# New unit orders, six weight slots and twenty products without a reader in a mixture-of-experts kernel

## The chip, the cores and the metric

The kernel runs on one core of a Trainium2 chip. The metric is the device time of one execution in microseconds (us); less is better. The core has TensorE (PE, matrix products), VectorE (DVE), ScalarE (ACT), GpSimd (POOL) and SyncE (SP, which here only issues transfers). Each engine takes its instructions in program order and waits on semaphores.

## The reference

`x` holds 4096 tokens of 128 numbers (128 samples of 32 steps); each sample has a subject number. Cut to what is computed:

```python
h = (x - mu) * rsqrt(var + 1e-05) * ln_g + ln_b            # per token
h_norm = (h - h.mean(1)) * rsqrt(h.var(1) + 1e-08)         # per sample, over its 32 steps
hyp = relu(subj_emb[ids] @ hyp_w1 + hyp_b1) @ hyp_w2 + hyp_b2
sty = relu(hyp @ sty_w1 + sty_b1) @ sty_w2 + sty_b2
gamma, beta = split(sty, 2)
h = h_norm * (softplus(gamma) + 1e-08) + beta
gates, idx = top_k(softmax(h @ router_w), 2)               # 2 of 8 experts
combine = scatter(gates / gates.sum(-1), idx)
hid = relu(einsum('nd,edf->nef', h, exp_w1) + exp_b1)      # 128 -> 512
eout = einsum('nef,efd->ned', hid, exp_w2) + exp_b2        # 512 -> 128
out = x + einsum('ned,ne->nd', eout, combine)
```

## The kernel before, in words

**Groups.** The tokens are worked in 8 groups of 512. For group g, DVE takes statistics (unit `st`) and reciprocals (`rs`), ACT the square root (`sd`) and the normalised rows (`za`, L445). PE transposes them (`tr`, L751), DVE centres them over the sample (`ce`, L575 to L577), ACT squares (`sq`, L452), DVE sums (`vt`, L588), ACT takes the root (`sx`), and DVE makes `hT` (`mix`, unit `mx`, L595 to L601). PE then makes the router's logits (`lg`, L761, an output of 8 columns for each of 4 blocks) and turns `hT` back into rows (`bk`, L769), which ACT copies twice into `H` (`rw`, L465). DVE picks two experts for each token (`ch`, L611 to L623), PE counts along the partitions (`ps`, L777 and L778), and DVE derives each token's place in its expert's region of a table in memory (`pl`, L633). A small chain at the start (`hp`, `hs`, `so`, `gm`) makes gamma and beta.

**Scatter.** POOL writes every group's rows into the table with 8 indirect transfers (`sn`, L386), 64 in all. `sn8g` waits for place g.

**Tiles.** After groups 1, 3, 5 and 7 DVE lists the full tiles of 128 rows (`li`). SP waits for the list and for all scatters of the phase, then loads the tiles (L322): 9, 16, 16 and 30 of them, 71 in all. Ahead of the last phase it also writes 8 blocks of filler (L309). For tile i, PE transposes it (`tu`, L793), ACT copies it out (`ev`, L480), PE makes the hidden layer in two halves (`fa`, `fb`, L805, two 128-column blocks each), ACT applies the relu to each half (`ra`, `rb`, L485), PE makes the second product (`sp`, L828), DVE adds the bias (`yb`, L701) and POOL scatters the result (`rt`, L393). DVE also copies the tile's first weights and biases out of `W` into `w1_tile` (`wc`, L692), a ring of 4; a copy waits until the relu of the tile four back has ended. A ring of 24 places holds the results `y`.

**Waits between tiles.** Up to tile 33 there is one PSUM buffer for `tu` and one for the hidden layer: `fa(i)` waits for `ra(i-1)`, `fb(i)` for `rb(i-1)`, `tu(i)` for `ev(i-1)`. From tile 34 (`SHARED`) there are two of each. `sp(i)` waits for `rb(i)` and for `yb(i-2)`, `ra(i)` for `sp(i-2)`, `ev(i)` for `fb(i-2)`.

**End.** When all results are written, SP loads them back, DVE and ACT weigh and add them, and SP writes the output.

**What sets the order.** One hand-held string for each of PE, ACT, DVE and POOL names the units in the order in which the engine takes them. SP's order is written out in code. A product of fp32 operands of full width is two passes in the trace (L805 x8 is one tile's `fa` and `fb`, L828 x8 one `sp`); a transpose is one pass. So a tile is 8 + 8 + 1 = 17 passes of PE.

Of the kernel before, what the change touches and what calls it, by code (L numbers as in the profile page):

```python
# [5 lines left out]
E, FF = 8, 512  # L6
# [30 lines left out]
hp0 hp1 hp2 hp3 tr0 hp4 tr1 lg0 bk0 tr2 bk1 ps0 tr3 lg1 bb0 ps1 bk2 lg2 ps2 bk3 lg3 tr4 ps3 tu0 tu1 fa0 tu2 fb0 fa1 tu3 lg4 fb1 sp0  # L37
fa2 bk4 fb2 sp1 tu4 fa3 tr5 fb3 sp2 tu5 fa4 sp3 fb4 tu6 ps4 fa5 sp4 fb5 tu7 fa6 fb6 sp5 tu8 fa7 sp6 fb7 fa8 fb8 sp7 tu9 sp8 tu10
fa9 lg5 fb9 tu11 bk5 fa10 tr6 fb10 sp9 tu12 fa11 ps5 fb11 sp10 tu13 fa12 sp11 fb12 tu14 fa13 fb13 sp12 tu15 fa14 sp13 fb14 tu16
tr7 fa15 tu17 lg6 fb15 sp14 fa16 sp15 fb16 tu18 bk6 fa17 sp16 fb17 tu19 ps6 fa18 tu20 fb18 sp17 fa19 sp18 fb19 tu21 fa20 fb20 sp19  # L40
# [65 lines left out]
def conditional_moe_kernel(nc, x, ids, ln_g, ln_b, subj_emb, hyp_w1, hyp_b1, hyp_w2, hyp_b2,  # L106
# [5 lines left out]
    with ctx:  # L112
# [166 lines left out]
        def _(sp):  # L279
# [14 lines left out]
            for g in range(3, GROUPS):  # L294
                load_x(g)
# [566 lines left out]
```

## Time and profile before

| | us |
|---|---|
| median of 3 runs (238.46 to 241.52) | 238.81 |
| the profiled execution | 241.23 |
| its span, first to last instruction | 239.5 |
| PE busy | 180.1 (75%) |
| ACT / DVE / POOL busy | 142.1 / 141.9 / 138.5 |

The page divides the span into 40 equal slices (6 us each) with the busy share of each engine in tenths. It also has the chain of work that ended last, groups of instructions by line with their mean durations, and waits by pair of engines. The timeline gives the start of an instruction, its duration and, in brackets, the engine's idle time before it with what ended that.

### The profile page before, as it was taken

To read this page: it belongs to the slowest core of one execution; us is meant where nothing else is said; L and a number is where in the kernel's file an instruction comes from. 1 tells how busy PE (TensorE), PEld (TensorE's weight loads), DVE (VectorE), ACT (ScalarE), POOL (GpSimd) and SP (SyncE) were. 2 spreads that over 40 slices of the span, in tenths; PEclk is the share of its full clock that TensorE was granted. 3 is DMA by queue.
4 is the path that set the end of the run, shared out by engine and by line. 5 is a ranking of instruction groups with operands and counts; after the bars stand their busy time and mean duration, and the time that the engine had idled before them with its cause. 6 is when DMAs were issued, how large, how long until landed. Compare 5 with 4: busy or idle time off the path is not lost.

```text
span 239.5 us, 5353 instructions
## 1 busy us (share of the span) xinstructions
PE 180.1 (75%) x1380; PEld 170.0 (71%) x1380; DVE 141.9 (59%) x599; ACT 142.1 (59%) x472; POOL 138.5 (58%) x155
## 2 busy tenths in 40 slices
PE   2616715537999998999998999999999999990000
PEld 1415605536999888998998989999999999980000
DVE  3899579877678787887568333333333333210795
ACT  2876421135667788777597666666666666640790
POOL 4000277777755776777767777777777763542000
PEclk9999999999999999999999999999999999997555
DMA  4799911125114611115521133655111111003995
GB/s 125 233 342 309 249 56 46 57 71 132 55 44 115 145 58 45 48 55 129 130 63 61 46 115 105 163 143 152 47 51 39 41 41 34 28 22 96 342 391 223
DMA packets 29483, 27.82 MB, mean 116 GB/s; under 512 B 5825, under 2 KB 22275, under 8 KB 29454
## 3 DMA queue, kind: packets, MB, share of 16 engines
q1 hardware_dynamic: 24590, 18.82, 28.3%
q0 software_dynamic: 4320, 8.43, 10.4%
q8 instruction: 13, 0.21, 0.4%
q10 hardware_dynamic: 544, 0.22, 0.4%
q14 instruction: 16, 0.13, 0.2%
HBM read 15.94 MB, written 11.97 MB: 117 GB/s over the span
## 4 chain that ended last, share of the span: by engine, by line
PE 60%; DVE 18%; ACT 7%; issue 5%; DMA 4%; SPq 3%; DVEq 0%; POOL 0%; POOLq 0%; ACTq 0%
PE ps L828 27%; PE ps L805 25%; ACT z L445 3%; PE ps L793 3%; DVE X L712 3%; ACT hid L485 3%; PE ps L761 2%; DMA W<-results 2%; DVE vz L588 2%; DMA X<-in_x_dram 2%; DVE zc L577 1%; DVE X L715 1%; PE ps L769 1%; DVE zsum L575 1%; PE ps L751 1%
## 5 line engine op out<-in xcount | busy, mean ns | idle before, releaser
L485 ACT ACTIVATE hid<-ps,w_tile 128x128 f32<-128x128 f32 x284 | 89.3, 373 | 42.5 <-PE ps L805 32.4
L386 POOL DMA_INDIRECT rows<-H,place x64 | 63.8, 998 | 48.7 <-DVE place L633 30.7
L393 POOL DMA_INDIRECT results<-y,tile_in x71 | 71.8, 1012 | 29.2 <-issue 17.4
L805 PE MATMUL ps<-xT,w_tile 128*128 128x128 f32 x568 | 86.0, 284 | 1.8 <-ACT hid L485 1.8
L828 PE MATMUL ps<-W,hid 128*128 x568 | 78.4, 282 | 0.8 <-ACT hid L485 0.6
L805 PEld LDWEIGHTS ps<-xT,w_tile 128*128 128x128 f32 x568 | 75.3, 197 | 3.7 <-ACT hid L485 2.6
L828 PEld LDWEIGHTS ps<-W,hid 128*128 128x128 f32 x568 | 69.8, 194 | 3.5 <-issue 1.7
L692 DVE COPY w_tile<-W 128x516 f32 x71 | 31.6, 447 | 43.5 <-ACT hid L485 41.9
L701 DVE TENSOR_TENSOR y<-ps,W 128x128 f32<-128x128 f32 x71 | 20.3, 286 | 29.3 <-PE ps L828 28.9
L480 ACT ACTIVATE xT<-ps 128x128 f32<-128x128 f32 x71 | 20.1, 283 | 4.1 <-PE ps L793 2.7
L793 PE MATMUL ps<-ident,tile_in 128*128 128x128 f32 x71 | 19.8, 283 | 2.8 <-ACT xT L480 1.4
L761 PEld LDWEIGHTS ps<-w_router,hT 128*128 128x128 f32 x64 | 11.9, 278 | 7.1 <-issue 6.4
L761 PE MATMUL ps<-w_router,hT 128*128 128x8 f32 x64 | 11.9, 314 | 6.1 <-DVE hT L601 6.0
L465 ACT ACTIVATE H<-ps 128x512 f32<-128x512 f32 x16 | 8.7, 601 | 12.5 <-PE ps L769 12.5
L504 ACT ACTIVATE W<-W,gate 128x128 f32<-128x128 f32 x32 | 10.2, 390 | 9.9 <-DMA W<-results 9.7
L445 ACT ACTIVATE z<-X,mrstd,rstd 128x128 f32<-128x128 f32 x32 | 13.1, 483 | 2.0 <-DVE mrstd L563 1.9
L712 DVE SCALAR_TENSOR_TENSOR X<-W,gate,X 128x128 f32<-128x128 f32 x32 | 9.1, 345 | 6.6 <-DMA W<-results 6.6
L793 PEld LDWEIGHTS ps<-ident,tile_in 128*128 128x128 f32 x71 | 10.3, 146 | 3.4 <-ACT xT L480 1.9
L751 PE MATMUL ps<-ident,z 128*128 128x128 f32 x32 | 7.3, 372 | 5.4 <-ACT z L445 4.2
L777 PE MATMUL ps<-run,lower 128*128 128x8 f32 x16 | 3.3, 281 | 9.3 <-DVE run L623 9.3
L777 PEld LDWEIGHTS ps<-run,lower 128*128 128x128 f32 x16 | 3.3, 257 | 9.8 <-DVE run L623 9.8
L751 PEld LDWEIGHTS ps<-ident,z 128*128 128x128 f32 x32 | 5.0, 192 | 6.9 <-issue 5.5
(124 smaller groups left out, 142.1 us busy)
## 6 DMA issues: line engine op xcount, KB each, us to landing
tile_in<-rows SPq DMA_DIRECT2D x71, 64.5 KB, 2.6
W<-results SPq DMA_DIRECT2D x16, 256.0 KB, 5.2
X<-in_x_dram SPq DMA_DIRECT2D x8, 256.0 KB, 4.1
W<-in_L_cond_exp_w_dram SPq DMA_DIRECT2D x1, 2048.0 KB, 11.8
W<-in_L_cond_exp_w_dram SPq DMA_DIRECT2D x8, 256.0 KB, 5.0
out_dram<-X SPq DMA_DIRECT2D x8, 256.0 KB, 4.4
results<-y,tile_in POOLq DMA_INDIRECT x71, 2.3
rows<-H,place POOLq DMA_INDIRECT x64, 2.4
```

The costliest lines, as they stand in the source:

```text
L386: pool.indirect_dma_start(out=rows[:, :], out_offset=bass.IndirectOffsetOnAxis(ap=place[:, g, k, i:i + 1], axis=0), in_=H[:, k, g, i, :], ...
L393: pool.indirect_dma_start(out=results[:, :], out_offset=bass.IndirectOffsetOnAxis(ap=tile_in[:, i, D:D + 1].bitcast(i32), axis=0), in_=y[: ...
L445: last = act.activation(z[:, g % 2, i, :], X[:, g, i, :], ACT.Identity, scale=rstd[:, g, i:i + 1], bias=mrstd[:, g, i:i + 1])
L480: act.activation(xT[:, i % 2, :], pX(i), ACT.Copy).then_inc(x_sb, 1)
L485: last = act.activation(hid[:, i % 2, c, :], pHid(i, c), ACT.Relu, bias=w1_tile[:, i % 4, FF + c:FF + c + 1])
L692: V.tensor_copy(w1_tile[:, i % 4, :], W[:, bass.ds(at_expert[i + LEAD], FF + FC)]).then_inc(w1_sb, 1)
L701: V.tensor_tensor(y[:, i % Y_RING, :], pY(i), W[:, bass.ds(w + B2_AT, D)], ALU.add).then_inc(y_sb, 1)
L712: last = V.scalar_tensor_tensor(X[:, g, i, :], back[1][:, g, i, :], gate[:, 1, GT * g + i:GT * g + i + 1], X[:, g, i, :], ALU.mult, ALU.add)
L761: last = mm(pL[:, E * i:E * (i + 1)], hT[:, g % 2, P * i:P * (i + 1)], w_router[:, :], start=True, stop=True)
L793: nc.tensor.transpose(pX(i), tile_in[:, i, 0:D], ident[:, :]).then_inc(x_ps, 1)
L805: last = mm(pHid(i, c), w1_tile[:, i % 4, c * P:(c + 1) * P], xT[:, i % 2, :], start=True, stop=True)
L828: last = mm(pY(i), hid[:, i % 2, c, :], W[:, bass.ds(w + (W2_AT + c * D), D)], start=(c == 0), stop=(c == FC - 1))
```

## The change

1. The four order strings are new. What moves where is shown below for three places.
2. `w1_tile` gets 6 places (W_RING) where it had 4, so a `wc` waits for the relu of the tile six back.
3. Twenty products of `ident` with `ident` (unit `kw`) go into the PSUM place of `y`; nothing reads them. They stand on PE as 5, 5, 1 and 9, all ahead of tile 0.
4. SP issues the transfer of the raw first biases right after the x of group 3, ahead of groups 4 to 7. It stood behind the first weights. `bb0`, the unit that turns them, moves up on PE and ACT.
5. POOL: 32 scatters, 6 results, 16 scatters, 2 results, 8 scatters, 6 results, 8 scatters, 57 results. Before: 40, 5, 8, 5, 8, 4, 8, 57.

```diff
 PE_ORDER = """
-hp0 hp1 hp2 hp3 tr0 hp4 tr1 lg0 bk0 tr2 bk1 ps0 tr3 lg1 bb0 ps1 bk2 lg2 ps2 bk3 lg3 tr4 ps3 tu0 tu1 fa0 tu2 fb0 fa1 tu3 lg4 fb1 sp0
+hp0 hp1 hp2 hp3 tr0 hp4 tr1 bb0 lg0 bk0 tr2 ps0 bk1 lg1 tr3 ps1 kw5 tr4 lg2 bk2 kw5 ps2 kw1 bk3 lg3 kw9 tu0 ps3 fa0 fb0 tu1 tr5
...
 ACT_ORDER = """
-hs1 sd0 hs2 sd1 za0 hs3 tb0 za1 so0 sq0 tb1 sd2 sd3 sd4 sx0 sq1 sx1 za2 za3 rw0 rw1 bb0 sq2 sx2 sq3 rw2 sx3 rw3 za4 sq4 sx4 ev0 sd5
+hs1 sd0 hs2 sd1 za0 hs3 za1 tb0 sq0 so0 tb1 sx0 sd2 sd3 bb0 sq1 za2 rw0 za3 sx1 sd4 rw1 sq2 za4 sd5 za5 sx2 sq3 sx3 rw2 rw3 ev0
...
 DVE_ORDER = """
-oh0 hs0 st0 st1 rs0 st2 rs1 st3 ce0 st4 gm0 vt0 ce1 mx0 vt1 rs2 rs3 mx1 ch0 ce2 pl0 vt2 ce3 ch1 mx2 pl1 vt3 li0 ch2 mx3 pl2 wc0
+oh0 hs0 st0 st1 rs0 rs1 st2 ce0 st3 vt0 gm0 mx0 ce1 rs2 rs3 ch0 vt1 st4 pl0 mx1 ce2 rs4 st5 ch1 rs5 vt2 pl1 ce3 mx2 vt3 li0 ch2
...
-Y_RING, IN_RING = 24, 16
+Y_RING, IN_RING, W_RING = 24, 16, 6
...
-            for g in range(3, GROUPS):
+            load_x(3)
+            sp.dma_start(b1raw[:, :], exp_b1.rearrange("e (c p) -> (e c) p", p=P)).then_inc(b1_in, 16)
+            for g in range(4, GROUPS):
                 load_x(g)
...
-                if i >= 4:
-                    dve.wait_ge(hid_sb, 2 * i - 6)
-                V.tensor_copy(w1_tile[:, i % 4, :], W[:, bass.ds(at_expert[i + LEAD], FF + FC)]).then_inc(w1_sb, 1)
+                if i >= W_RING:
+                    dve.wait_ge(hid_sb, 2 * (i - W_RING) + 2)
+                V.tensor_copy(w1_tile[:, i % W_RING, :], W[:, bass.ds(at_expert[i + LEAD], FF + FC)]).then_inc(w1_sb, 1)
...
+            def keep_warm(n):
+
+                for _ in range(n):
+                    mm(pY(0), ident[:, :], ident[:, :], start=True, stop=True)
```

On DVE, early in the program, from the router's choice of group 0 to the places of group 0. Before, with the second `hT` ahead and a centring (L575 to L577) in between:

```order
L595 RECIPROCAL A<-sdt 128x16
L596 TENSOR_TENSOR A<-A,GG 128x16
L600 TENSOR_TENSOR hT<-zc,A 128x512
L601 TENSOR_TENSOR hT<-hT,betaT 128x512
L611 COPY L<-ps 128x32
...
L623 SCALAR_TENSOR_TENSOR run<-again,M 128x32
L575 TENSOR_REDUCE zsum<-ps 128x16
L576 TENSOR_SCALAR zsum<-zsum 128x16
L577 TENSOR_TENSOR zc<-ps,zsum 128x512
L628 TENSOR_TENSOR base<-ps,base 128x16
...
L633 TENSOR_REDUCE place<-prod 128x8
```

The same place after the change:

```order
L612 COPY L<-ps 128x32
...
L624 SCALAR_TENSOR_TENSOR run<-again,M 128x32
L589 TENSOR_REDUCE vz<-sq 128x16
L590 TENSOR_SCALAR vt<-vz,g 128x16
L555 BN_STATS stats<-X 128x6 x4
L558 BN_AGGR mv<-stats 128x2 x4
L629 TENSOR_TENSOR base<-ps,base 128x16
...
L634 TENSOR_REDUCE place<-prod 128x8
L596 RECIPROCAL A<-sdt 128x16
```

The `hT` of group 1 and the centring of group 2 now stand behind `place` of group 0; the statistics of group 4, which stood far ahead, stand in front of it.

On PE, around the transpose of tile 0 (L793 before, L794 after; L838 are the new products). Before:

```order
L769 MATMUL ps<-ident,hT 128x128 x4
L761 MATMUL ps<-w_router,hT 128x8 x4
L751 MATMUL ps<-ident,z 128x128 x4
L777 MATMUL ps<-run,lower 128x8
L778 MATMUL ps<-run,ones 128x8
L793 MATMUL ps<-ident,tile_in 128x128 x2
L805 MATMUL ps<-xT,w_tile 128x128 x2
L793 MATMUL ps<-ident,tile_in 128x128
L805 MATMUL ps<-xT,w_tile 128x128 x4
```

After:

```order
L770 MATMUL ps<-ident,hT 128x128 x4
L762 MATMUL ps<-w_router,hT 128x8 x4
L838 MATMUL ps<-ident 128x128 x9
L794 MATMUL ps<-ident,tile_in 128x128
L778 MATMUL ps<-run,lower 128x8
L779 MATMUL ps<-run,ones 128x8
L806 MATMUL ps<-xT,w_tile 128x128 x4
L794 MATMUL ps<-ident,tile_in 128x128
L752 MATMUL ps<-ident,z 128x128 x4
```

Nine new products stand directly ahead of the first tile, and the counting of group 3 directly behind its transpose.

On PE, among the last twenty tiles. Before, two forms alternate: one tile's halves around the second product of the tile before it, the next tile's two halves in one piece right ahead of the second product:

```order
L805 MATMUL ps<-xT,w_tile 128x128 x2
L793 MATMUL ps<-ident,tile_in 128x128
L805 MATMUL ps<-xT,w_tile 128x128 x4
L828 ISA
L828 MATMUL ps<-W,hid 128x128
...
L805 MATMUL ps<-xT,w_tile 128x128 x2
L793 MATMUL ps<-ident,tile_in 128x128
L828 ISA
```

After, one form: both halves of tile i, the transpose of tile i+2, the second product of tile i-1:

```order
L806 MATMUL ps<-xT,w_tile 128x128 x4
L794 MATMUL ps<-ident,tile_in 128x128
L829 ISA
L829 MATMUL ps<-W,hid 128x128
...
L806 MATMUL ps<-xT,w_tile 128x128 x4
```

A tile's second product now always has the next tile's whole first product between itself and its own first product. This form begins at about tile 5. Also, the counting of group 4 (`ps4`) stood behind `tu6` and now stands behind `tu9`.

## Rows read from the trace of the kernel before

**Rows 1.** The page: busy tenths of PE and POOL in 40 slices, granted clock.

```profile
PE   2616715537999998999998999999999999990000
POOL 4000277777755776777767777777777763542000
PEclk9999999999999999999999999999999999997555
```

**Rows 2.** The page: chain of work that ended last, by engine.

```profile
PE 60%; DVE 18%; ACT 7%; issue 5%; DMA 4%; SPq 3%; DVEq 0%; POOL 0%; POOLq 0%; ACTq 0%
```

**Rows 3.** Timeline, 12 to 46 us: start us, duration us, engine, line, what.

```profile
12.81 0.86 DVE L554 BATCH_NORM_STATS2 stats<-X 128x6 f32<-128x128 f32 x4
21.30 0.25 DVE L595 RECIPROCAL A<-sdt 128x16 f32<-128x16 f32 x1
23.12 0.18 DVE L611 COPY L<-ps 128x32 f32<-128x32 f32 x1
25.15 0.67 DVE L575 TENSOR_REDUCE zsum<-ps 128x16 f32<-128x512 f32 x1
27.14 0.18 DVE L628 TENSOR_TENSOR base<-ps,base 128x16 f32<-128x16 f32 x1 [0.38 <-PE ps L778]
28.39 1.16 POOL L386 DMA_INDIRECT rows<-H,place  x1 [24.63 <-DVE place L633]
31.05 0.69 DVE L588 TENSOR_REDUCE vz<-sq 128x16 f32<-128x512 f32 x1 [2.96 <-ACT sq L452]
44.76 0.69 DVE L601 TENSOR_TENSOR hT<-hT,betaT 128x512 f32<-128x512 f32 x1
```

**Rows 4.** Timeline, 48 to 72 us: first tile, and two costs of the same group.

```profile
51.16 5.25 SPq L322 DMA_DIRECT2D tile_in<-rows  x9
53.98 0.45 PE L793 MATMUL ps<-ident,tile_in 128*128 128x128 f32 x1 [1.37 <-DMA tile_in<-rows]
59.28 1.72 PE L761 MATMUL ps<-w_router,hT 128*128 128x8 f32 x8
61.84 1.92 PE L828 MATMUL ps<-W,hid 128*128 x8
65.51 1.06 PE L828 MATMUL ps<-W,hid 128*128 x8
```

**Rows 5.** Timeline of PE: second product of tile 8, and the last two.

```profile
79.85 1.15 PE L828 MATMUL ps<-W,hid 128*128 x8
213.08 2.05 PE L828 MATMUL ps<-W,hid 128*128 x16 [0.17 <-issue]
```

**Rows 6.** Chain of work that ended last, 143 to 150 us: start, duration, what.

```profile
144.67 0.89 PE ps L805 x8
145.56 1.06 PE ps L828 x8
```

**Rows 7.** Timeline of POOL: starts of scatters and of result writes.

```profile
68.85 0.96 POOL L386 DMA_INDIRECT rows<-H,place  x1 [0.30 <-issue]
73.47 0.96 POOL L386 DMA_INDIRECT rows<-H,place  x1 [3.66 <-DVE place L633]
133.45 1.14 POOL L386 DMA_INDIRECT rows<-H,place  x1 [0.31 <-issue]
134.89 1.00 POOL L393 DMA_INDIRECT results<-y,tile_in  x1 [0.30 <-issue]
170.87 1.06 POOL L393 DMA_INDIRECT results<-y,tile_in  x1 [0.30 <-issue]
172.24 0.98 POOL L393 DMA_INDIRECT results<-y,tile_in  x1 [0.30 <-issue]
193.31 1.00 POOL L393 DMA_INDIRECT results<-y,tile_in  x1 [0.30 <-issue]
216.30 0.98 POOL L393 DMA_INDIRECT results<-y,tile_in  x1 [0.30 <-issue]
```

**Rows 8.** Timeline of SP's queue: the last phase's tiles.

```profile
147.18 18.42 SPq L322 DMA_DIRECT2D tile_in<-rows  x30
```

More of the change, by code:

```diff
@@ new lines @@
+sp0 tu2 fa1 fb1 tu3 fa2 sp1 fb2 fa3 tu4 fb3 sp2 fa4 tu5 fb4 tu6 sp3 fa5 fb5 tu7 sp4 fa6 bk4 fb6 lg4 tu8 sp5 fa7 sp6 fb7 fa8 fb8
+sp7 sp8 tu9 ps4 tu10 fa9 bk5 fb9 lg5 tu11 fa10 fb10 tu12 sp9 fa11 fb11 tu13 sp10 ps5 tr6 fa12 fb12 tu14 sp11 fa13 fb13 tu15 sp12
+fa14 fb14 tu16 sp13 fa15 fb15 tu17 sp14 fa16 fb16 tu18 sp15 lg6 bk6 fa17 fb17 tu19 tr7 sp16 fa18 fb18 tu20 sp17 ps6 fa19 fb19 tu21
+sp18 fa20 fb20 tu22 sp19 fa21 fb21 tu23 sp20 fa22 fb22 tu24 sp21 fa23 fb23 tu25 sp22 fa24 fb24 tu26 sp23 bk7 sp24 fa25 fb25 tu27
@@ new lines @@
+lg7 fa26 fb26 tu28 sp25 fa27 ps7 fb27 tu29 sp26 fa28 fb28 tu30 sp27 fa29 fb29 tu31 sp28 fa30 fb30 tu32 sp29 fa31 fb31 tu33 sp30
+fa32 fb32 tu34 sp31 fa33 fb33 tu35 sp32 fa34 fb34 tu36 sp33 fa35 fb35 tu37 sp34 fa36 fb36 tu38 sp35 fa37 fb37 tu39 sp36 fa38 fb38
+tu40 sp37 fa39 fb39 tu41 sp38 fa40 fb40 tu42 sp39 fa41 fb41 sp40 tu43 fa42 fb42 tu44 sp41 fa43 fb43 tu45 sp42 fa44 fb44 tu46 sp43
+fa45 fb45 tu47 sp44 fa46 fb46 tu48 sp45 fa47 fb47 tu49 sp46 fa48 fb48 tu50 sp47 fa49 fb49 tu51 sp48 fa50 fb50 tu52 sp49 fa51 fb51
@@ new lines @@
+rb23 ev25 ra24 rb24 ev26 rw7 ra25 rb25 ev27 ra26 rb26 ev28 ra27 rb27 ev29 ra28 rb28 ev30 ra29 rb29 ev31 ra30 rb30 ev32 ge0 ra31
+rb31 ev33 ra32 rb32 ev34 ra33 rb33 ev35 ra34 rb34 ev36 ra35 rb35 ev37 ra36 rb36 ev38 ra37 rb37 ev39 ra38 rb38 ev40 ra39 rb39 ev41
+ra40 rb40 ev42 ra41 rb41 ev43 ra42 rb42 ev44 ra43 rb43 ev45 ra44 rb44 ev46 ra45 rb45 ev47 ra46 rb46 ev48 ra47 rb47 ev49 ra48 rb48
+ev50 ra49 rb49 ev51 ra50 rb50 ev52 ra51 rb51 ev53 ra52 rb52 ev54 ra53 rb53 ev55 ra54 rb54 ev56 ra55 rb55 ev57 ra56 rb56 ev58 ra57
@@ L71 @@
+yb26 wc31 yb27 wc32 ga0 yb28 wc33 yb29 wc34 gb0 yb30 wc35 yb31 wc36 yb32 wc37 yb33 wc38 yb34 wc39 yb35 wc40 yb36 wc41 yb37 wc42
+yb38 wc43 yb39 wc44 yb40 wc45 yb41 wc46 yb42 wc47 yb43 wc48 yb44 wc49 yb45 wc50 yb46 wc51 yb47 wc52 yb48 wc53 yb49 wc54 yb50 wc55
+yb51 wc56 yb52 wc57 yb53 wc58 yb54 wc59 yb55 wc60 yb56 wc61 yb57 wc62 yb58 wc63 yb59 wc64 yb60 wc65 yb61 wc66 yb62 wc67 yb63 wc68
+yb64 wc69 yb65 wc70 yb66 yb67 yb68 yb69 yb70
 """
@@ L209, in conditional_moe_kernel @@
         tile_in = sb("tile_in", [P, NT, ROW])
[L210 removed]
+        w1_tile = sb("w1_tile", [P, W_RING, FF + FC])
         xT = sb("xT", [P, 2, P])
@@ L484, in relu @@
                 for c in (2 * half, 2 * half + 1):
-                    last = act.activation(hid[:, i % 2, c, :], pHid(i, c), ACT.Relu, bias=w1_tile[:, i % 4, FF + c:FF + c + 1])
+                    last = act.activation(hid[:, i % 2, c, :], pHid(i, c), ACT.Relu, bias=w1_tile[:, i % W_RING, FF + c:FF + c + 1])
                 last.then_inc(hid_sb, 1)
@@ L804, in first_product @@
                 for c in (2 * half, 2 * half + 1):
-                    last = mm(pHid(i, c), w1_tile[:, i % 4, c * P:(c + 1) * P], xT[:, i % 2, :], start=True, stop=True)
+                    last = mm(pHid(i, c), w1_tile[:, i % W_RING, c * P:(c + 1) * P], xT[:, i % 2, :], start=True, stop=True)
                 last.then_inc(hid_ps, 1)
@@ L832, in second_product @@
                     experts_of(i + 1)
-            do = {"hp": style, "tr": turn_z, "lg": logits, "bk": turn_back, "ps": positions, "bb": turn_biases, "tu": turn_rows,
+            def keep_warm(n):
+                for _ in range(n):
+                    mm(pY(0), ident[:, :], ident[:, :], start=True, stop=True)
+            do = {"hp": style, "kw": keep_warm, "tr": turn_z, "lg": logits, "bk": turn_back, "ps": positions, "bb": turn_biases, "tu": turn_rows,
                   "fa": lambda i: first_product(i, 0), "fb": lambda i: first_product(i, 1), "sp": second_product}
```

44 lines of the change are left out of this document (13 added, 31 removed).

## The prediction

> **What bounds the kernel now.** I read the page's slices first. PE is busy in the first nine slices by fits, at 9 tenths or more from slice 10 to 35, and idle in the last four [rows 1]; the chain that ended last is 60% PE and 18% DVE [rows 2]. So there are three stages. The reader is to see for each what ends last.
>
> Up to 54 us the way is a relay. The first scatter leaves POOL at 28.39, right after DVE's place of group 0; 16 scatters later SP loads tiles, at 51.16, and tile 0 is turned at 53.98 [rows 3, 4]. The transfers and POOL's queue set this; PE mostly waits.
>
> From 54 to 215.1 us (213.08 + 2.05) PE is the bound [rows 5]. Eight passes back to back take 0.89 us in the chain, so a pass is 0.111 [rows 6]. The work ahead of the last product of tile 8 is about 177 passes, and the rest 1109: 62 tiles of 17, less one transpose, plus the units of groups 4 to 7 that remain (56).
>
> After 215.1 comes the final gathering. The last result is issued at 216.30 [rows 7]; neither the gathering nor what it waits for changes, so I move it as a block.
>
> POOL is the near bound. Its result writes start every 1.33 us from 134.89 to 193.31 (45 of them, so 58.42/44), without waiting; only the last twelve have slack [rows 7]. So POOL caught up with PE just 20 us before the end, and a PE that gets much faster meets it.
>
> **The change part by part.**
>
> *First scatter.* Ahead of place 0, DVE no longer makes the second `hT` (21.30 to 23.12, 1.82 us) nor the third centring (25.15 to 27.14, of which 0.38 is a wait: 1.61), and that wait goes too, as PE's count no longer stands behind other work. The statistics of one group come in: 0.86 and their aggregation, about 1.3 together [rows 3]. So 1.82 + 1.61 + 0.38 - 1.3 = 2.5 us earlier, and tile 0 can be turned at 51.5 where it was 53.98. Bounds: 2.1 without the wait, 3.0 if the first centring also starts sooner. `bb0` moves into PE and ACT queues that wait for DVE there; the transfer of its operand pushes the x of groups 4 to 7 and the weights back by about one issue, and they are used more than 10 us later. I cost both at nothing; uncovered, they would be under 1 us.
>
> *The 20 products.* Passes are at two paces: one second product takes 1.92 us at 61.84 (0.24 a pass) and 1.06 at 65.51 [rows 4]. The page's granted clock reads 9 (90% or more of 2.4 GHz) from the start and the lower level (1.2 GHz) only in the tail [rows 1]; the durations say that PE was at the lower pace until about 64, and I go by them. A product is 0.48 us at that pace. The first eleven (5.3 us) lie where PE waits for DVE. The nine start behind the fourth logits. Before, `hT` of group 3 ended at 45.45. New, DVE is 2.5 earlier at place 0, has the two moved units (3.4), one more statistics (1.3) and two pairs of reciprocals (0.7) to do, and a 2.96 us wait for a square is filled by them [rows 3]: 45.45 - 2.5 + 3.4 + 1.3 + 0.7 - 3.0 = 45.4. Turning back is half of a logit group, the logits 1.72 [rows 4]: 48.2 to 49. Nine products end at 52.6 to 53.3. So tile 0 is turned at 53.3, 1.8 later than its data allow: the products give back most of the 2.5.
>
> What they may buy is the pace. Before, PE worked nearly without a gap from 57.1 to 64 before it rose, 7 us, part of it the 8-column logits. New, it is busy from about 46 with only small gaps, full-width products from 49. I take the rise at 55. Before, tile work from 57.1 to 64 ran at half pace: about 3.5 us lost. That is the most there is to win here; the least is nothing.
>
> The Trainium skill ("TensorE: Matmul & The Clock Gate", part 1, "What's actually happening") says that the ramp penalty is below 1% of a typical kernel's span and not worth modelling; by it this term would be under 2.4 us and the 1.8 us delay would eat nearly all of it.
>
> *Tiles 0 to 8.* Before, from 53.98 to 80.84, 26.9 us. New: a start of 3.2 us until the first second product (turn, copy out, two halves, two relus), then about 155 passes at 0.111, 17.2 us, and 2 us for the single buffers' waits among the first tiles: 22.4. From 53.3 this is 75.7 instead of 80.84, 5.1 earlier. Tile 9's data do not hold it: the 32nd scatter moves from 68.85 to 66.4 [rows 7].
>
> *The rest.* Ideal: 1109 x 0.111 = 123.1 us. Before it took 215.1 - 80.9 = 134.2, so 11.1 are lost to waits. Part of this is visible in the chain: the second product behind two whole halves takes 1.06 instead of 0.89 [rows 6], once per two tiles, since its second relu has only just been released. With the new form a second product has 8 foreign passes and a transpose (1.0 us) ahead of it; this 0.17 goes away 18 times over the last 36 tiles, 3.1 us. Among tiles 9 to 34 waits of this sort also occur; ACT's normalising and row copies and its table load stay. I take 6.5 us of loss for the whole: 8.0 less 1.5. Bounds: 3 (only table load, normalising and tail) and 11.1 (all waits reappear elsewhere).
>
> *Six weight slots.* DVE waits long for relus before its copies, but PE never waits for a copy as far as the page shows; nothing from this term. It allows the new order more than it pays.
>
> *POOL and the last phase.* `ps4` now stands behind `tu9`, so place 4 is known at 75.7 + 0.5 + 1.0 = 77.2. Scatter 33 started at 73.47 after 3.66 us of idling [rows 7]; now six results fill that time, and it starts at 77.5. Behind it stand all other scatters and 65 results. At 1.305 per scatter (68.85 - 28.39 over 31), the last scatter starts at 77.5 + 31 x 1.305 + 8 x 1.33 = 128.6, where it was 133.45: 4.9 earlier. The last phase's loads then start at 142.3 instead of 147.18 [rows 8], and tile 41 lands 2.8 later (as 51.16 to 53.98 [rows 4]), at 145.1. PE wants it after 583 of the 1109 passes: 75.7 + 64.7 + 3.5 = 143.9. So a wait of 1.2 us is new; what is late next is nothing, since loads come every 0.6 us.
>
> *Sum.* PE ends at 75.7 + 123.1 + 6.5 + 1.2 = 206.5 instead of 215.1: 8.6 us. POOL's last result could start at 77.5 + 32 x 1.305 + 64 x 1.33 = 204.4, just before PE needs it (207.7). The profiled execution took 241.23 with a span of 239.5; taking 8.6 off the median of 238.81 gives 230.2.
>
> **The rivals.**
>
> *A, forecast:* 226.5 to 233.9.
>
> *B, the new form saves nothing:* ACT takes strictly copy-out, relu, relu, and every group's normalising stalls it; the loss stays 11.1. PE ends at 211.1 and the time is 234.8, within 2%. For it: ACT is 142 us busy on the same work. Against it: between tiles ACT needs about 1.5 us of the 1.89 a tile takes PE.
>
> *C, the pace rises no sooner than before* (64): the nine products cost their 1.8 and buy nothing. 3.5 worse: 233.7, on the border.
>
> *D, POOL decides:* place 4 comes some us later (tile 9 or its chain is late) and all that stands behind moves with it. Above 3 us of lateness each us costs one. A second way: a result write takes 1.06 us where DVE's weight copy runs beside it and 0.98 where not [rows 7]; if all 57 overlap, 57 x 0.03 over the mean, 1.9 us, still under PE's end. So 230 to 234. On this the Trainium skill ("DMA: Bandwidth & Descriptors", "SWDGE vs HWDGE vs iDMA") says that VectorE's two-port modes lock GpSimd out of writing descriptors; the trace agrees, with 0.08 us a time.
>
> *E, slower:* place 4 so late that POOL's queue ends the kernel. 2% slower is 4.8 us, a last result at 221.1; POOL needs 126.9 us from scatter 33, so place 4 would have to come at 94, 17 us late. That takes a stall of all first tiles, such as ACT's one-file order holding each of nine tiles by 2 us. Time then 244.
>
> *F, better:* no new wait and a loss of only 3: PE would end at 201.8, but POOL's last result at 204.4, 11.9 before 216.30, caps it at 226.9; with the first scatter 0.5 earlier and all behind it, and POOL's pitch at its best, 225.
>
> **How the numbers follow.** A 0.56, B 0.12, C 0.08, D 0.11, E 0.04, F 0.09. Within 2% (233.9 to 243.6, about what a measurement can tell from no change) lie B, half of C and a third of D: 0.12 + 0.04 + 0.04 = 0.20, and I take 0.19; slower 0.04; faster 0.77. The range must reach from F to past B: 225 to 236. A alone is 226.5 to 233.9.
>
> **What would show it.** First scatter at 25.4 to 26.3. The nine products at about 49 to 53, tile 0's transpose right behind them. A second product at 1.06 us already before 60. Tile 9's transpose near 75, scatter 33 near 77.5 with little idling before it. Tile 41's transpose with a short wait on its load near 145. Two tiles of the last thirty in 3.8 us instead of 3.95. PE's end near 206.5. The forecast fails if DVE's chain before place 0 is not shorter, if the pace stays low into the sixties, or if PE shows waits on relus of 0.2 us a tile.

## The result, and the profile after

| | before | changed |
|---|---|---|
| median, us | 240.14 (4 runs, 238.46 to 241.52) | 229.77 (4 runs, 228.54 to 230.55) |
| ratio to before, 95% interval | | 0.957 (0.947 to 0.966) |
| profiled execution / its span | 241.23 / 239.5 | 228.54 / 226.8 |
| start of the last result write | 216.30 | 203.98 |

The changed kernel is 4.3% faster: 10.4 us between the medians. The two profiled executions differ by more, 12.7 us, since the one of before is slower than its median and the one after is the fastest of its four. Two differences have to be explained, then: that of the medians, and how the profiled one splits.

The page of the changed kernel, the three slice rows that answer [rows 1] (tenths busy of PE and POOL in 40 slices, here of 5.7 us, and the granted clock in tenths), and its chain by engine, which answers [rows 2]:

```profile
PE   2536478799999999999999896999999999980000
POOL 5000477777777777777777777777777777551000
PEclk9999999958999999999999999999999999996555
```

```profile
PE 52%; DVE 24%; DMA 7%; issue 6%; POOL 4%; SPq 4%; ACT 2%; DVEq 0%; POOLq 0%; ACTq 0%
```

Counted from 1, PE is dense from slice 9 on where it was from slice 11 (the prediction's "slice 10 to 35" counts from 0), with one dip (the 6 in slice 25). The granted clock shows something that before did not: it dips in slices 9 and 10, at 46 to 52 us, although PE is busier there than before.

The timeline of the changed kernel, start us, duration us, engine, line, what, in brackets the idle time ahead and what ended it. First the relay up to the first tiles, which answers [rows 3, 4]:

```profile
25.28 1.16 POOL L387 DMA_INDIRECT rows<-H,place  x1 [21.52 <-DVE place L634]
...
47.56 4.85 SPq L323 DMA_DIRECT2D tile_in<-rows  x9
```

```profile
44.68 0.63 PE L770 MATMUL ps<-ident,hT 128*128 128x128 f32 x4 [0.96 <-DVE hT L602]
...
46.94 4.19 PE L838 MATMUL ps<-ident 128*128 128x128 f32 x18
50.92 0.42 PE L794 MATMUL ps<-ident,tile_in 128*128 128x128 f32 x1
51.85 1.49 PE L806 MATMUL ps<-xT,w_tile 128*128 128x128 f32 x8
...
54.27 1.15 PE L829 MATMUL ps<-W,hid 128*128 x8 [0.39 <-ACT hid L486]
```

The first scatter starts 3.1 us earlier, the first loads 3.6 earlier, tile 0 is turned 3.1 earlier. The nine products (18 passes, 4.19 us) stand right ahead of it and have no idle time behind them. The second product of tile 0 is recorded with 1.15 us for its eight passes at 54.27, where before it took 1.92 at 61.84.

POOL, SP's queue and PE around the phases, which answer [rows 5, 7, 8]:

```profile
75.67 0.96 POOL L387 DMA_INDIRECT rows<-H,place  x1 [0.65 <-DVE place L634]
...
126.34 0.98 POOL L387 DMA_INDIRECT rows<-H,place  x1 [0.30 <-issue]
...
203.98 0.98 POOL L394 DMA_INDIRECT results<-y,tile_in  x1 [0.34 <-DVE y L702]
```

```profile
129.50 8.54 SPq L310 DMA_DIRECT2D rows<-filling  x8
139.89 18.35 SPq L323 DMA_DIRECT2D tile_in<-rows  x30
```

```profile
73.77 0.27 PE L794 MATMUL ps<-ident,tile_in 128*128 128x128 f32 x1
...
141.95 0.30 PE L794 MATMUL ps<-ident,tile_in 128*128 128x128 f32 x1 [2.23 <-DMA tile_in<-rows]
...
202.05 1.15 PE L829 MATMUL ps<-W,hid 128*128 x8 [0.17 <-issue]
```

Tile 9 is turned at 73.77, scatter 33 starts at 75.67 with 0.65 us of idling before it where there were 3.66, and the last scatter at 126.34 where it was 133.45. The 2.23 us in front of tile 41 (the dip of slice 25) are new: its data have not landed. PE ends at 202.05 + 1.15 = 203.2, 11.9 earlier.

The chain of work that ended last, 149.9 to 151.9 us, which answers [rows 6]:

```profile
149.91 0.11 PE ps L794
150.02 0.89 PE ps L829 x8
150.91 0.89 PE ps L806 x8
151.81 0.11 PE ps L794
```

Every tile now takes 1.90 us (151.81 - 149.91), two take 3.8, and the 1.06 of [rows 6] is gone.

### The profile page after: what moved, and what is told of

Same layout as the page of the kernel before. It is cut to its first block, busy times and chain, and to the rows that moved or that the text cites. A ratio compares the mean times of both kernels' runs of the same rounds, so it can differ in the third digit from the quotient of the medians.

```text
span 226.8 us, 5433 instructions
## 1 busy us (share of the span) xinstructions
PE 178.8 (79%) x1420; PEld 171.5 (76%) x1420; DVE 141.7 (62%) x599; ACT 139.6 (62%) x472; POOL 138.2 (61%) x155
## 4 chain that ended last, share of the span: by engine, by line
PE 52%; DVE 24%; DMA 7%; issue 6%; POOL 4%; SPq 4%; ACT 2%; DVEq 0%; POOLq 0%; ACTq 0%
PE ps L829 22%; PE ps L806 21%; DVE X L713 3%; POOL rows L387 3%; PE ps L794 3%; PE ps L762 3%; PE ps L838 2%; DVE X L716 2%; SPq L309 2%; DMA X<-in_x_dram 2%; DVE ix L617 1%; DVE stats L555 1%; DMA W<-results 1%; SPq L310 1%; POOL results L394 1%
## 5 line engine op out<-in xcount | busy, mean ns | idle before, releaser
L486 ACT ACTIVATE hid<-ps,w_tile 128x128 f32<-128x128 f32 x284 | 81.8, 368 | 38.3 <-PE ps L806 36.1
L806 PE MATMUL ps<-xT,w_tile 128*128 128x128 f32 x568 | 77.4, 277 | 1.3 <-ACT hid L486 0.7
L829 PE MATMUL ps<-W,hid 128*128 x568 | 75.7, 276 | 0.7 <-ACT hid L486 0.4
L806 PEld LDWEIGHTS ps<-xT,w_tile 128*128 128x128 f32 x568 | 70.1, 193 | 2.3 <-issue 1.7
L829 PEld LDWEIGHTS ps<-W,hid 128*128 128x128 f32 x568 | 69.0, 192 | 1.8 <-issue 1.6
L481 ACT ACTIVATE xT<-ps 128x128 f32<-128x128 f32 x71 | 20.8, 292 | 10.4 <-PE ps L794 10.4
L794 PE MATMUL ps<-ident,tile_in 128*128 128x128 f32 x71 | 19.7, 278 | 2.3 <-DMA tile_in<-rows 2.2
L762 PEld LDWEIGHTS ps<-w_router,hT 128*128 128x128 f32 x64 | 10.8, 255 | 5.9 <-issue 5.5
L762 PE MATMUL ps<-w_router,hT 128*128 128x8 f32 x64 | 10.9, 297 | 5.2 <-DVE hT L602 5.1
L794 PEld LDWEIGHTS ps<-ident,tile_in 128*128 128x128 f32 x71 | 10.4, 146 | 2.6 <-issue 2.4
L770 PE MATMUL ps<-ident,hT 128*128 128x128 f32 x32 | 6.3, 333 | 4.3 <-DVE hT L602 4.3
L838 PE MATMUL ps<-ident 128*128 128x128 f32 x40 | 9.5, 423 | 0.0
L838 PEld LDWEIGHTS ps<-ident 128*128 128x128 f32 x40 | 8.8, 326 | 0.0
```

The lines of the kernel that those rows point to most:

```text
L481: act.activation(xT[:, i % 2, :], pX(i), ACT.Copy).then_inc(x_sb, 1)
L486: last = act.activation(hid[:, i % 2, c, :], pHid(i, c), ACT.Relu, bias=w1_tile[:, i % W_RING, FF + c:FF + c + 1])
L762: last = mm(pL[:, E * i:E * (i + 1)], hT[:, g % 2, P * i:P * (i + 1)], w_router[:, :], start=True, stop=True)
L794: nc.tensor.transpose(pX(i), tile_in[:, i, 0:D], ident[:, :]).then_inc(x_ps, 1)
L806: last = mm(pHid(i, c), w1_tile[:, i % W_RING, c * P:(c + 1) * P], xT[:, i % 2, :], start=True, stop=True)
L829: last = mm(pY(i), hid[:, i % 2, c, :], W[:, bass.ds(w + (W2_AT + c * D), D)], start=(c == 0), stop=(c == FC - 1))
```

## The experiments

All ratios are to the kernel before in the same set of runs, with the 95% interval. The kernel before took 239.3, 240.2 and 241.3 us (medians) in the three sets, so times of different sets are compared by their ratios. A gain in us behind a ratio is the ratio's share of 240 us; where the medians say something clearly different, both are given. No experiment leaves out a part of the computation; the products taken out or put in have no reader.

### The changed kernel again, and without the twenty products

> The changed kernel again, as the measure for the three beside it. Expected 229 to 230 us and a ratio near 0.957. The time at which TensorE's passes go from 0.24 to 0.11 us was 52 us in the first profile; the theory that executions differ mainly by this moment expects each us of delay to cost half a us, so runs spread over some 2 us with lower mean granted clocks in the longer ones.

229.42 us profiled, median 230.17, ratio 0.960 (0.954 to 0.965): the first measurement holds. The six executions spread over 2.2 us (228.98 to 231.16), as expected, but their mean granted clocks don't follow: the three shorter ones have 0.952, 0.938 and 0.932, the three longer ones 0.946, 0.947 and 0.945. So the theory that the moment of the rise makes the spread found no support here. It isn't refuted either, since the record counts the low start as full clock (last section).

```diff
 PE_ORDER = """
-... lg1 tr3 ps1 kw5 tr4 lg2 bk2 kw5 ps2 kw1 bk3 lg3 kw9 tu0 ps3 fa0
+... lg1 tr3 ps1 tr4 lg2 bk2 ps2 bk3 lg3 tu0 ps3 fa0
```

> The changed kernel without the twenty products of ident with ident. Theory: they bring the faster pace forward. Without them tile 0 is turned a little earlier (at its data, near 50.1 instead of 50.9), but tiles 0 to 2 run at 0.24 us a pass until 57 to 60; the last product of tile 8 ends 1.5 to 3 us later than 73.8, and the kernel takes 1 to 2.5 us more than the changed one in the same job. Rival (the pace rises with the tiles' own work just as well, and the nine products only delay): equal or 0.5 to 1 us less.

Measured: 230.59, ratio 0.960 (0.955 to 0.966), the same as with them: the rival's case, not the 1 to 2.5 us of the theory. Its timeline of PE:

```profile
49.84 0.45 PE L794 MATMUL ps<-ident,tile_in 128*128 128x128 f32 x1 [2.44 <-DMA tile_in<-rows]
...
51.19 2.05 PE L806 MATMUL ps<-xT,w_tile 128*128 128x128 f32 x8
...
54.10 1.78 PE L829 MATMUL ps<-W,hid 128*128 x8
...
55.82 1.06 PE L806 MATMUL ps<-xT,w_tile 128*128 128x128 f32 x8
```

Tile 0 is turned 1.1 us earlier (49.84, not 50.92), the first products run at the slow pace (2.05 for 8 passes), and the pace rises at about 55.5 by the tiles' own work. By tile 9 the two are level: 74.20 without, 74.12 with (the repeated run). So in this set the products buy about what they cost.

Why they buy so little, the windows of the changed kernel show. Columns: the stretch and its length, busy time and instructions of PE, PEld, DVE, ACT and POOL, granted clock, DMA share, GB/s:

```profile
44.00:48.00 4.00, 3.17 (x17) 2.96 (x18) 3.21 (x10) 1.09 (x2) 3.09 (x4) 0.72 0.15 49
48.00:52.00 4.00, 4.00 (x21) 4.00 (x21) 3.66 (x21) 0.28 (x1) 3.09 (x4) 0.50 0.58 140
52.00:56.00 4.00, 3.61 (x28) 3.38 (x29) 3.52 (x21) 2.10 (x7) 3.08 (x4) 0.93 0.42 110
```

The clock rose at the end of the second five products (at 44.68 four transposes take 0.63 us) and fell again, to 1.2 GHz from about 46 to 52 (granted 0.50). The nine products run wholly at the low level (4.19 us for 18 passes), and at about 52.5, 1.6 us behind them, the high one is back. In the repeated run it had fallen before these transposes, not behind them:

```profile
44.61 1.08 PE L770 MATMUL ps<-ident,hT 128*128 128x128 f32 x4 [0.42 <-DVE hT L602]
```

So the eleven early products lift the clock in both traces, and the lift is gone before tile 0. What is won against 55.5 is three microseconds at double pace. The first tiles have waits of their own in that stretch (0.39, 0.31 and 0.16 us between 54 and 60), which probably hide part of it, and 1.1 of it goes for the products themselves.

### The products in the old order

```diff
 PE_ORDER = """
-... lg1 bb0 ps1 bk2 lg2 ps2 bk3 lg3 tr4 ps3 tu0 tu1 fa0
+... lg1 bb0 ps1 kw5 bk2 lg2 kw5 ps2 kw1 bk3 lg3 tr4 ps3 kw9 tu0 tu1 fa0
```

> The kernel before with the twenty products at the like places (5, 5, 1, and 9 directly ahead of tile 0's transpose). Theory: the pace rises during or right behind the nine products, near 53 to 56 instead of 64, and the products end near the time at which tile 0 lands, so 2 to 4 us less. Rival (they delay the first tile by up to 2 us and the old tile order cannot use the pace in the first tiles): within 1 us of no change.

Measured: 238.81 (11 runs, 238.13 to 239.50), ratio 0.993 (0.990 to 0.996): 1.8 us faster (1.4 between the medians), a little under the 2 to 4 expected. Tile 0 is turned 2.3 later and the pace has risen by then:

```profile
52.29 4.19 PE L837 MATMUL ps<-ident 128*128 128x128 f32 x18
56.27 0.37 PE L793 MATMUL ps<-ident,tile_in 128*128 128x128 f32 x1
...
60.63 1.06 PE L828 MATMUL ps<-W,hid 128*128 x8
```

So the products bring the rise forward here, from about 64 to 56.5. The times say more than the trace: the 22 runs of before in that set lie in two groups, 239.1 to 239.8 and 240.6 to 243.0, and the 11 with products all lie within 1.4 us. That the upper group of before is the one in which the pace rises late fits this and the next experiment's two traces. It wasn't shown run by run: the mean granted clocks of both groups are the same (0.954 to 0.957), and no execution of the lower group was profiled.

### The new order of the first groups alone

The new strings of PE, ACT and DVE up to the logits, rows and places of groups 2 and 3, and SP's earlier transfer of the biases; from tile 0 on the old order, no products.

```diff
 PE_ORDER = """
-hp0 hp1 hp2 hp3 tr0 hp4 tr1 lg0 bk0 tr2 bk1 ps0 tr3 lg1 bb0 ps1 bk2 lg2 ps2 bk3 lg3 tr4 ps3 tu0 tu1 fa0
+hp0 hp1 hp2 hp3 tr0 hp4 tr1 bb0 lg0 bk0 tr2 ps0 bk1 lg1 tr3 ps1 tr4 lg2 bk2 ps2 bk3 lg3 ps3 tu0 tu1 fa0
```

> The kernel before with the new orders up to the fourth logits on TensorE, the fourth row copies on ScalarE and the third places on VectorE, and the new order of input transfers; no extra products, everything later as before. Theory: the relay gains 3 us: first scatter near 25.3 instead of 28.4, tile 0 turned near 50.5 instead of 54.0; since TensorE bounds the rest, the whole kernel gains 2 to 3.5 us. Rival (the gain is given back at the first tiles, where ScalarE's old order still waits, or at place 4): under 1 us.

Measured: 236.69, ratio 0.987 (0.981 to 0.993): 3.2 us faster, as the theory had it, with an interval of 1.7 to 4.7 (four executions at 235.9 to 236.8, two at 239.2 and 239.4). Tile 0 is turned at 50.82, 3.2 earlier. Its profiled execution is one of the four; there the pace rises at about 57.5. In the trace of a kernel with the same beginning (the one with the new tail too, below) it rises at about 61. Second products of PE, of this kernel and then of that one:

```profile
58.60 1.06 PE L829 MATMUL ps<-W,hid 128*128 x8
```

```profile
59.47 1.90 PE L829 MATMUL ps<-W,hid 128*128 x8
```

The instructions ahead of both are the same and within 0.15 us of each other. So the moment of the rise differs by 3 us or more from one execution to the next. The Trainium skill ("TensorE: Matmul & The Clock Gate", "What's actually happening") says that this moment is variable from run to run; the two traces agree, with 3.7 us between them.

### The new form of the last tiles alone

From tile 36 on the new strings of PE, ACT and DVE.

```diff
 PE_ORDER = """
-... tu38 fa36 fb36 sp35 fa37 tu39 sp36 fb37 tu40 fa38 fb38 sp37 ...
+... fa36 fb36 tu38 sp35 fa37 fb37 tu39 sp36 fa38 fb38 tu40 sp37 ...
```

> The kernel before with the new orders of TensorE, ScalarE and VectorE from tile 36 on alone. Theory: the wait of 0.17 us on the second relu, once per two tiles, goes away: two tiles take 3.79 us instead of 3.96 from about 144 us on, and the kernel takes 2.5 to 3.1 us less. Rival (GpSimd's result writes are what TensorE meets at the end): it caught up at 195 us, so at most 1.5 us less.

Measured: 237.44, ratio 0.983 (0.978 to 0.988): 4.1 us faster by the ratio, 2.7 between the medians, 3.6 by the profiled executions (span 235.9), with 2.5 to 3.1 expected. The traces show what of the 3.6 is the form: from tile 36's transpose to the end of PE it is 73.3 us before (141.8 to 215.1) and 70.4 here (141.5 to 211.9), so 2.9. Another 0.3 was won ahead of tile 36, where the kernels are the same, and 0.4 between PE's end and the last result. The form itself shows in PE's timeline:

```profile
148.03 1.06 PE L805 MATMUL ps<-xT,w_tile 128*128 128x128 f32 x8
148.93 0.27 PE L793 MATMUL ps<-ident,tile_in 128*128 128x128 f32 x1
149.04 1.06 PE L828 MATMUL ps<-W,hid 128*128 x8
149.93 1.06 PE L805 MATMUL ps<-xT,w_tile 128*128 128x128 f32 x8
```

1.90 us a tile (149.93 - 148.03), with nothing else changed. PE was already 99.9% busy in this stretch before (55.94 us of 56 from 144 to 200), so busy time could not have told: the waits sat inside the modelled length of the second product. The count of matrix instructions tells: 483 in those 56 us before, 503 in this kernel.

### Both, and what they leave

> The kernel before with the new start and the new tail together, the old order between and on GpSimd, no products. Alone the start brought 1.3% (3.2 us) and the tail 1.7% (4.1 us). Theory (they lie in different stretches, both on TensorE's path): the sum, 2.8 to 3.2% or about 7 us less than before. Rival (the tail's gain meets GpSimd's queue once the start is also early, or tile 41's data): less than 5.5 us.

Measured: 235.04, ratio 0.974 (0.967 to 0.981), 6.3 us faster, where the two alone make 3.0% together and this makes 2.6% (the theory had 7 us, the rival less than 5.5). The intervals overlap, so it doesn't tell full addition from some loss. Its trace is the ruler for the rest. Up to the end of tile 8 (two parts of PE's timeline):

```profile
53.51 0.47 PE L794 MATMUL ps<-ident,tile_in 128*128 128x128 f32 x1 [2.31 <-ACT xT L481]
53.78 1.06 PE L806 MATMUL ps<-xT,w_tile 128*128 128x128 f32 x4
...
76.88 1.15 PE L829 MATMUL ps<-W,hid 128*128 x8
```

Here the old order of the first tiles shows a fault that I hadn't priced: `tu1` stands ahead of `fa0`, and with a single buffer it waits 2.31 us for ACT's copy of tile 0, while `fa0` could go. The new order has `fa0` directly behind `tu0` and the count: at 51.19 without products, 2.6 earlier than 53.78. Some 0.9 of that is another move: `tu0` itself stood behind the count of group 3 (50.76 here, 49.84 in front of it). Tile 8 ends at 78.0 here and at 73.9 in the changed kernel, 4.1 earlier; 76.3 in the kernel with only the new start, whose pace rose early. So 2.4 to 4.1 us is what the order of the first tiles brings together with the products, and 1.9 to 3.6 without them (74.4). No run changed that order alone.

### POOL's order

The string of the one kernel put into the other.

```diff
 POOL_ORDER = """
-... sn31 sn32 ... sn39 rt0 ... rt4 sn40 ... sn47 rt5 ... rt9 sn48 ...
+... sn31 rt0 ... rt5 sn32 ... sn47 rt6 rt7 sn48 ...
```

> The kernel before with the new order of GpSimd alone: six results between scatter 32 and 33, and 2 instead of 5 between the scatters of groups 5 and 6. Place 4 is known at 73.4 there, so the six results fill a wait of 3.7 us but last 8: scatter 33 starts near 78 instead of 73.5, later waits of 1 us each close part of it. Theory: the last scatter starts 1 to 3 us later, tile 41's data pass TensorE's need and hold it by up to 2 us: the kernel takes 0 to 2 us more. Rival (the new queue order is itself a gain): 1 us less or better.

Measured: 241.15 (12 runs), ratio 1.000 (0.996 to 1.004): nothing gained, nothing lost. The last scatter starts 2.1 us later (135.56), as expected, and POOL idles 2.45 and 4.79 us for places, but the expected wait in front of tile 41 isn't in the trace: in the old order PE wants that tile late enough.

> The changed kernel with GpSimd's order of before: 40 scatters ahead of the first result. There, scatter 33 waits for place 4, which stands behind tile 9's transpose, while the results of tiles 0 to 5 are ready. Theory: GpSimd idles some 8 us from 67 on (place 4 is known at 75.4), the last scatter starts 5 to 6 us later than 126.3, tile 41's data hold TensorE by about 8 us instead of 2.5, and the kernel takes 5 to 7 us more than the changed one. Rival (the new queue order is neutral, as it was in the kernel before): within 1 us.

Measured: 238.34, ratio 0.988 (0.981 to 0.995), against 0.960 for the changed kernel: about 7 us worse (8.2 between the medians of the two sets), and 10.4 by the spans of the two profiles (238.0 and 227.6). The old string loses much in the new kernel:

```profile
75.83 0.96 POOL L387 DMA_INDIRECT rows<-H,place  x1 [8.77 <-DVE place L634]
```

```profile
150.09 0.45 PE L794 MATMUL ps<-ident,tile_in 128*128 128x128 f32 x1 [10.23 <-DMA tile_in<-rows]
150.33 2.06 PE L829 MATMUL ps<-W,hid 128*128 x8
152.18 1.92 PE L806 MATMUL ps<-xT,w_tile 128*128 128x128 f32 x8
154.10 1.69 PE L829 MATMUL ps<-W,hid 128*128 x8
155.63 1.06 PE L806 MATMUL ps<-xT,w_tile 128*128 128x128 f32 x8
```

With scatter 33 held for a place that the new order makes late, POOL idles 8.77 us with results to write, all later scatters shift, and the last phase's tiles come 10 us too late. On top, the clock falls during the wait: PE's 25 passes from 150.33 to 155.63 take 5.3 us where 2.8 is the pace, about 2.5 us more. So the new POOL order gains nothing by itself and is a condition of the rest.

### Four places for the copied weights

```diff
-Y_RING, IN_RING, W_RING = 24, 16, 6
+Y_RING, IN_RING, W_RING = 24, 16, 4
```

`wc4` moves from ahead of `ch3` to ahead of `yb0` on DVE, since it has to wait for a relu now.

> The changed kernel with four places for copied weights instead of six; the fifth copy, which would wait for a tile not yet begun, moves behind the second list. Theory: the places bring nothing by themselves, TensorE never waits for a copy: within 0.5 us of the changed kernel. Rival (the new order lives on the six places): copies that stand ahead of result additions on VectorE now wait for relus of later tiles and hold the additions; TensorE waits for y, 0.1 us a tile or more, 5 us and up in all.

Measured: 231.44, ratio 0.966 (0.960 to 0.970), 1.3 us above the repeated changed kernel, more than the 0.5 expected, with intervals that overlap. The trace doesn't show the cost at the copies but here:

```profile
142.19 0.45 PE L794 MATMUL ps<-ident,tile_in 128*128 128x128 f32 x1 [2.86 <-DMA tile_in<-rows]
142.43 2.06 PE L829 MATMUL ps<-W,hid 128*128 x8
144.28 1.62 PE L806 MATMUL ps<-xT,w_tile 128*128 128x128 f32 x8
145.85 1.06 PE L829 MATMUL ps<-W,hid 128*128 x8
```

The wait for tile 41, 2.86 us here, 2.57 and 2.23 in the two traces of the changed kernel, was followed by a fallen clock in this one alone. The windows of 142 to 144, of this kernel and of the repeated changed one:

```profile
142.00:144.00 2.00, 1.81 (x8) 1.77 (x9) 0.00 (x0) 0.28 (x1) 1.70 (x2) 0.51 0.64 173
```

```profile
142.00:144.00 2.00, 1.44 (x11) 1.36 (x12) 0.00 (x0) 0.28 (x1) 1.39 (x3) 1.00 0.53 142
```

That is worth 1.6 us, and the spans of the two traces differ by only 1.1 (228.7 and 227.6), so this trace needs no cost of the places. Whether it also explains the medians needs a kernel without the wait; that is the next one.

### The filler ahead of the wait for the scatters

SP writes 8 blocks of filler between the last scatter and the last phase's loads, 8.5 us of issuing, though the filler only needs the list. It goes ahead of the wait:

```diff
+                if p == PHASES - 1:
+                    fill()
                 for g in range(LISTED[p - 1] + 1 if p else 0, LISTED[p] + 1):
                     sp.wait_ge(sent[g], 16 * TOPK * GT)
                 if p == PHASES - 1:
-                    fill()
                     sp.wait_ge(filled, 16 * (E + 1))
```

> The changed kernel, but SyncE issues the eight filler transfers of the last phase before it waits for the last scatters, not after. Theory: the last phase's loads are held by 8.5 us of filler issue behind the last scatter (loads from 139.9); with the fillers ahead they start near 130 to 132, TensorE's wait of 2.2 us for tile 41 goes, and the kernel takes 2 to 2.4 us less. Rival (GpSimd's queue is right behind TensorE): its last result cannot come earlier, gain under 0.5 us.

Measured: 225.89 (225.67 to 226.94), ratio 0.942 (0.937 to 0.947), 4.3 us faster than the changed kernel, where 2 to 2.4 were expected.

```profile
123.69 8.74 SPq L310 DMA_DIRECT2D rows<-filling  x8
134.38 19.00 SPq L323 DMA_DIRECT2D tile_in<-rows  x30
```

```profile
139.33 0.27 PE L795 MATMUL ps<-ident,tile_in 128*128 128x128 f32 x1
...
199.21 1.15 PE L830 MATMUL ps<-W,hid 128*128 x8 [0.17 <-issue]
```

```profile
201.15 0.98 POOL L395 DMA_INDIRECT results<-y,tile_in  x1 [0.33 <-DVE y L703]
```

The loads start 5.5 us earlier and tile 41 is turned without a wait. POOL has no pause of over 0.35 us left between scatter 33 and the last result, where the changed kernel had six of 0.6 to 1.0 us behind 193: it is now level with PE, and a faster PE alone would gain little more. The spans differ by 3.3 us (227.6 - 224.3), of which the wait is 2.6. That the medians differ by 4.3 fits executions in which the wait also drops the clock, as in the trace above; it was not shown for those runs. This version beats both kernels, at 5.8% under before. And it is the clean base on which to ask the two open questions again:

> The fillers ahead of the last wait, and without the twenty products. In the traces of the changed kernel with and without them the last product of tile 8 ended at the same time (74.1 and 74.2), as the first tiles are held by their own waits. Theory: the products are worth nothing: within 0.5 us of the kernel with early fillers (225.9). Rival (they win where nothing later hides it): 1 us more.

Measured: 226.88, ratio 0.942 (0.936 to 0.947), against 0.942 with the products, but in another set. Inside its own set there is a kernel with the products, the next one: it took 226.13, 0.75 less. The traces lean the same way: without products the pace rises at 57.0 and tile 9 is turned at 74.68, with them at 73.55 and 73.89. So the products are worth between nothing and 1 us in the new order, and these runs don't settle how much.

> The fillers ahead of the last wait, with four places for copied weights. With late fillers four places took 1.3 us more, and in that trace the wait for tile 41 (2.9 us) was followed by 3.5 us of passes at the slow pace, worth 1.6 us. Theory (the places themselves cost nothing; the wait drops the clock in some executions): with the wait gone, within 0.4 us of six places with early fillers. Rival (the copies hold result additions): again 1.2 us more.

Measured: 226.13, ratio 0.940 (0.934 to 0.945), not slower than with six (225.89 in the other set). So the places themselves cost nothing. The 1.3 us of the four places goes with the wait for tile 41, by its trace through the clock.

## Why the prediction was right or wrong, point by point

The forecast was 230.2 us within 225 to 236, from a gain of 8.6. The medians came at 229.77 and 230.17, gains of 10.4 and 9.1. The end came out nearly as forecast, the steps less so: the profiled pair gained 11.9 on PE. That the time is met within half a microsecond is luck in part: I took 8.6 off 238.81, a base 1.3 below the median that four executions gave, and the gain was 0.5 to 1.8 larger.

**First scatter: too small.** Forecast 2.5 us earlier, measured 3.1 (28.39 to 25.28), just outside the bounds that I gave (2.1 to 3.0). The wrong term is the 1.3 us of statistics that "come in": in the old order they stood ahead of place 0 too, only earlier (they are the 12.81 of [rows 3]). So 3.8 us go out (1.82 + 1.61 + 0.38) and nothing comes in. The missing 0.7 is nearly all DVE's waits among the first centrings: 1.27 us for PE's transpose ahead of the first one and 0.16 for x, where before it was 0.55 and 0.23 for x. The loads moved 3.6. The new start alone, as experiment, moves tile 0 by 3.2 and the time by 3.2, so by the middle of its interval (1.7 to 4.7) this term passes whole to the end.

**Where the nine products stand: 2 us off.** I put them at 49 to 53.3; they ran from 46.94 to 51.0. DVE's `hT` of group 3 was done at 44.68 where I had 45.4, and turning back and the logits took 2.3 us together where the range went up to 3.6. So they gave back 1.1 us, not 1.8. Their length (4.0 us until tile 0's turn, for 4.3) was right.

**The pace: right as an event, wrong as a gain.** I forecast the rise at 55 and it came at 52.5. But I compared with before's 64 and put the whole difference down to the products. That is the step that failed. In the new order the pace rises at 55.5 and 57.0 without them (two traces) and between 49.9 and 53.2 with them (six traces), so most of the way from 64 is the new orders' own. Which of their moves does it stays open. The place of `tu1` is a candidate: it keeps PE idle behind tile 0's turn, 1.39 us before and 2.3 with the new start. But no run moved it alone, and with it in its old place the rise still came at 57.5 and 61.2 once the start was new. In the old order the products are worth 1.8 us. The rule of the Trainium skill ("TensorE: Matmul & The Clock Gate", "What's actually happening") that I set against this term, a ramp penalty below 1% of the span, fits what the products bring: up to 1 us here (0.4%), 1.8 there (0.7%).

**Tiles 0 to 8: the duration right, the start too late.** Forecast 22.4 us from tile 0's turn, measured 23.0 (50.92 to 73.9). Against before 7.1 us are gained here (81.0 to 73.9) where I had 5.1. By the traces of the experiments 3.0 of them are the new start (78.0 with it) and 4.1 the order of the first tiles, with the products and the moment of the rise in it.

**The rest: right in sum, its split mis-sized.** From tile 8 to the end of PE I had 123.1 + 6.5 + 1.2 = 130.8 us; measured 203.2 - 73.9 = 129.3. The wait for tile 41 is 2.2 to 2.6, not 1.2: PE wanted it at 139.7 (4.2 earlier than forecast) and its data came at 141.95 (3.1 earlier). The loss beside it is 4.0, not 6.5. The new form on the last 35 tiles alone saves PE 2.9 us in the trace, close to my 0.17 us eighteen times (3.1). And between tiles 9 and 35 the waits went almost entirely: the trace of before lists ten of 0.16 to 0.58 us between 84 and 144 us, together 2.9, and that of the changed kernel two, 0.18 and 0.59, between 74 and 140. From 84 to 140 PE carries out 485 matrix instructions where it had 449. I had granted this stretch 1.5 (the 8.0 less 1.5); the instructions say about 4, and no run changed it alone.

**Six places: right.** Nothing, as the kernel without the wait for tile 41 shows.

**POOL and the last phase: right in mechanism.** Scatter 33 at 75.67 and the last at 126.34 where I had 77.5 and 128.6, both early by the 1.8 of tile 8 and a little. POOL's last result stayed 0.8 us behind PE's end. What I said of it only in part: with the old string, the changed kernel loses about 7 us. In a sum of gains this edit stands at nothing; it is what all the others stand on.

**The sum, as it came.** By the profiled pair, at the last result's start, 12.3 us: 3.0 the new start, 4.1 the order of the first tiles (its share of luck in the pace included), 3.3 the form of the last tiles (6.3 for both parts in the kernel with both, less 3.0; 2.9 of it on PE), and 1.9 the middle, which is about 4 less the 2.2 of the new wait. The first tiles and the middle are differences of traces, not experiments. By the medians start and tail are 6.3 and all the rest 3 to 4 us.

**The rivals.** B (the form saves nothing) fell: alone it saves 2.7 to 4.1. C (the pace rises no sooner) fell, but its verdict that the products buy nothing is nearly what the runs show. In D, 57 x 0.03 is 1.7, not 1.9; it changes nothing. D and E needed a late place 4, and it came early. F (better) had the right direction in the middle, and lost to the wait for tile 41; without that wait, the kernel with the early filler reaches 225.9, a microsecond under F's 226.9.

## What to carry to other kernels

Read in a trace not only that an engine is slow in a stretch but what hole stands ahead of it: one transpose in front of ready work kept PE idle for 2.3 us. Where an engine reads as fully busy, count its instructions per stretch; the second product's wait lay inside "busy" and was worth 3 us. After a gain, ask what is late next: the filler between two waits held no tile before and was worth 4 us afterwards, and the order of a queue that gains nothing alone can be worth 7 in the company of the others. And compare kernels inside one set where you can: a comparison across sets had made the products look worth nothing, and their own set says up to 1 us.

## What the runs showed of the hardware

**A wait can cost more than itself.** In front of tile 41 PE waited 2.23, 2.57 and 2.86 us in three traces; behind the last the granted clock was 0.51 for 2 us and 1.6 us went to it. Behind a wait of 10.23 us it was 2.5. Whether the length of the wait or the execution decides, four traces don't tell.

**The early lift of the clock didn't last.** In the changed kernel the granted clock was 0.50 from 46 to 52 us while PE was 79 to 100% busy by its records in those windows. The fall came among the logits of group 3 in this trace, and 2.8 us sooner, just behind a 2.71 us wait of PE for DVE's counts, in the repeated one. What exactly made it fall was not tried.

**The recorded clock misses its own start.** In the kernel without products all windows from 40 us on say 1.00, and yet 8 passes take 2.05 us at 51.19 and 1.06 at 55.82. The recorded duration of eight passes (1.9 to 2.05 us, or 1.06) is the safer reading.

**The extra 0.08 us of a result write** beside DVE's copy of weights [rows 7] is not the rule. Before, 17 of the 41 writes that overlap a copy took over 1.03 us, and none of the other 30; in the changed kernel it is 6 of 45. It was not the subject of a run.
